# First expert's first step ahead of the gate, another order at the end of cross attention, and unread products in TensorE's gaps there

## The diff under test

It has four parts. The groups of the first step's hidden layer all run in the cross attention block, and ScalarE does the gelus of the first two of them there; for this `hf` and `hh` take the memory of `x1` and `q2s`. In the experts block the low parts of step 0 stand ahead of the gate's choice, those of step 1 are interleaved with it, the exp comes after step 0's gelus, the gate's turn comes one step later, and the first two `add`s come after the low parts of steps 2 and 3. The end of cross attention has another order on ScalarE and VectorE, and the memset of the gate's tile is done by GpSimd in that block. TensorE gets five products `keep_busy` that nobody reads, between its turns and products there.

```diff
@@ memory
+            x1 = lsb("x1", [P, NT, D])
+            w.hf, w.hh = x1[:].rearrange("p (c t) d -> p c (t d)", c=HID // P), q2s[:, 0:2, :, :]
...
@@ cross attention, GpSimd
                 residual(B - 1)
+                pool.memset(w.selw[:], 0.0).then_inc(w.zeroed, 1)
...
@@ cross attention, ScalarE
+                def first_gelu(ch):
+                    if ch == 0:
+                        act.wait_ge(w.loaded[0], 48)
+                        act.wait_ge(s["q_tile"], B * T)
+                        act.wait_ge(s["x1bo"], B)
+                    act.wait_ge(w.hidden_ps, ch + 1)
+                    act.activation(w.hf[:, ch, :], psum[:, ch, :], ACT.Gelu_apprx_tanh,
+                                   bias=w.b1[:, 0, ch:ch + 1]).then_inc(w.gelu, 1)
+                    act.activation(w.hh[:, 0, ch, :], psum[:, ch, :], ACT.Gelu_apprx_tanh,
+                                   bias=w.b1[:, 0, ch:ch + 1]).then_inc(w.gelu_high, 1)
+
                 finish(B - 1, CU)
                 at2_T(0)
-                finish(B - 1, CU + 1)
                 at2_T(1)
                 at2_T(2)
+                finish(B - 1, CU + 1)
                 finish(B - 1, CU + 2)
                 finish(B - 1, CU + 3)
                 root2(0)
+                root2(1)
                 at2_T(3)
-                root2(1)
                 x2_T(0)
                 root2(2)
                 x2_T(1)
                 root2(3)
+                act.activation(mx_spare[:], epsc[:], ACT.Gelu_apprx_tanh).then_inc(s["warm"], 1)
                 x2_T(2)
+                first_gelu(0)
                 x2_T(3)
+                first_gelu(1)
...
@@ cross attention, VectorE
                 sums2(0)
+                sums2(1)
                 for u in range(CU + 3, CU + CLEAD):
                     finish(B - 1, u)
-                sums2(1)
                 hat2(0)
                 sums2(2)
                 hat2(1)
                 sums2(3)
+                hat2(2)
                 low2(0)
-                hat2(2)
                 hat2(3)
...
@@ cross attention, TensorE
+                def keep_busy(columns):
+                    pe.matmul(psum[:, bankO, 0:columns], ident[:], c["wq2"][:, 0:columns // P, :], start=True, stop=True)
+
                 finish(B - 1, CU + 4)
+                keep_busy(4 * P)
+                keep_busy(4 * P)
                 turn_at2(3)
+                keep_busy(3 * P)
                 cross_out(3)
                 turn_x2(0)
+                keep_busy(4 * P)
+                logits(0)
                 turn_x2(1)
-                logits(0)
+                keep_busy(4 * P)
                 logits(1)
                 turn_x2(2)
                 first_hidden(0)
...
                 first_hidden(1)
                 logits(3)
+                first_hidden(2)
+                first_hidden(3)
...
@@ experts, ScalarE
-                act.wait_ge(s["gate_step"], 3)
-                act.activation(pr[:], pr[:], ACT.Exp).then_inc(s["gate_exp"], 1)
...
-                hidden(0, 0)
+                hidden(0, 0, range(2, C))
+                act.wait_ge(s["gate_step"], 3)
+                act.activation(pr[:], pr[:], ACT.Exp).then_inc(s["gate_exp"], 1)
                 hidden(0, 1)
+                hidden(0, 2)
                 act.wait_ge(s["sel_ps"], 1)
                 act.activation(selS[:], psum[:, SEL_BANK, :], ACT.Copy).then_inc(s["selS"], 1)
-                for k in range(2, HEAD):
+                for k in range(3, HEAD):
                     hidden(0, k)
...
@@ experts, VectorE
                     if step[0] in MEANWHILE:
-                        low_chunk(0, 0, MEANWHILE.index(step[0]))
+                        low_chunk(0, 1, MEANWHILE.index(step[0]))
...
                 link(v.tensor_tensor(pr[:], pr[:], per_tile(m[:]), ALU.subtract))
+                low(0, 0)
                 choose(v, link, s["gate_exp"], pr, left, hit, sel, m, w.order, per_tile, all_tiles)
...
-                for k in range(1, HEAD):
-                    slot(0, k)
+                for k in range(2, HEAD):
+                    low(0, k)
+                for k in range(2, HEAD):
+                    add(0, k - 2)
...
@@ experts, TensorE
-                for c in range(2, C):
-                    hidden(0, 0, c)
-
...
+                slot(0, 1)
                 for c in range(C):
-                    hidden(0, 1, c)
+                    hidden(0, 2, c)
                     if c == C - 1:
                         turn_sel()
-                    down(0, 0, c)
-                for k in range(2, HEAD):
+                    down(0, 1, c)
+                for k in range(3, HEAD):
                     slot(0, k)
```

## The computation

```python
x = _layernorm(x + _L0_attn_ref(x, ...))
x = _layernorm(x + _L0_xattn_ref(x, ctx_1024, ...))     # out @ wo.T + bo is its last step
x = _layernorm(x + _L0_ffn_ref(x, ...))

def _L0_ffn_ref(x, Wg, bg, W1, b1, W2, b2):
    gate_probs = softmax(x @ Wg + bg)
    _, top_idx = top_k(gate_probs, 2)
    expert_mask = one_hot(top_idx, 8).sum(-2)
    selected = gate_probs * expert_mask
    selected = selected / (selected.sum(-1, keepdims=True) + 1e-08)
    h = gelu(einsum('bsf,efh->bseh', x, W1) + b1)
    expert_out = einsum('bseh,ehf->bsef', h, W2) + b2
    return einsum('bsef,bse->bsf', expert_out, selected)
```

## The kernel as it stood

| | before |
|---|---|
| time, median of 3 runs | 728.41 us (728.16 to 730.49) |
| time of the profiled execution | 725.53 us |
| its span | 723.8 us |
| TensorE busy | 665.4 us, 92% |
| ScalarE busy | 563.5 us, 78% |
| VectorE busy | 551.8 us, 76% |
| GpSimd busy | 345.8 us, 48% |

### One profiled run, no edit

How to read it: one execution, slowest core, us unless ns; L and a number is a source line. 1 busy time by engine, 2 the same in 40 slices (tenths; PEclk the granted TensorE clock), 3 DMA queues, 4 the chain that set the end, 5 groups by cost and what they waited for, 6 DMA issues and landing times. The chain is left out here.

```text
span 723.8 us, 16269 instructions
## 1 busy us (share of the span) xinstructions
PE 665.4 (92%) x5628; PEld 494.1 (68%) x5628; DVE 551.8 (76%) x1351; ACT 563.5 (78%) x875; POOL 345.8 (48%) x344
## 2 busy tenths in 40 slices
PE   4889999999999999999998788999689999999993
PEld 1356666676666766667677546888668888888882
DVE  5667777778777787777887498886765887787877
ACT  3668778788887888878865578998478999999993
POOL 4537766777667776777778413225000332133300
PEclk9989999999999999999999999999869999999997
DMA  3799999999999999999992200000004122122101
GB/s 127 297 376 356 392 389 401 400 386 403 393 394 383 380 393 384 381 393 372 394 376 106 60 1 1 1 0 1 1 1 149 65 83 87 30 87 87 58 0 59
DMA packets 34433, 156.48 MB, mean 216 GB/s; under 512 B 5995, under 2 KB 12447, under 8 KB 16959
## 3 DMA queue, kind: packets, MB, share of 16 engines
q1 hardware_dynamic: 33503, 154.56, 56.2%
q10 hardware_dynamic: 864, 1.05, 0.5%
HBM read 83.04 MB, written 72.56 MB: 215 GB/s over the span
## 5 line engine op out<-in xcount | busy, mean ns | idle before, releaser
L305 POOL TENSOR_SCALAR neg<-neg,nmax 128x512 f32<-128x512 f32 x128 | 214.2, 1674 | 98.0 <-DVE nmax L471 95.0
L471 DVE CUSTOM_DVE_ANT_0 neg<-psum,bd 128x512 f32<-128x512 f32 x256 | 175.4, 689 | 78.3 <-PE psum L624 76.3
L370 ACT ACTIVATE staged<-psum 128x1024 f32<-128x1024 f32 x121 | 124.3, 1027 | 54.6 <-PE psum L610 48.4
L377 ACT ACTIVATE probT<-psum 128x512 f32<-128x512 f32 x256 | 149.8, 597 | 17.2 <-PE psum L632 15.2
L632 PE MATMUL psum<-ident,neg 128*128 128x128 f32 x1024 | 155.3, 274 | 2.5 <-POOL neg L305 2.1
L632 PEld LDWEIGHTS psum<-ident,neg 128*128 128x128 f32 x1024 | 126.6, 141 | 30.6 <-issue 8.0
L624 PE MATMUL psum<-ksz,qus 128*128 128x512 f32 x256 | 135.5, 529 | 0.0
L1525 DVE TENSOR_TENSOR hl<-hf,hh 128x512 fp32r<-128x512 f32 x128 | 93.8, 738 | 37.9 <-ACT hh L1474 35.3
L1470 ACT ACTIVATE hf<-psum,b 128x512 f32<-128x512 f32 x128 | 88.2, 689 | 12.5 <-PE psum L1621 5.5
L1474 ACT ACTIVATE hh<-psum,b 128x512 fp32r<-128x512 f32 x128 | 87.3, 682 | 0.0
L610 PE MATMUL psum<-pos,qvs 32*128 32x512 f32 x256 | 64.6, 509 | 17.3 <-issue 10.6
(11 more groups left out here) (169 smaller groups left out, 1080.5 us busy)
## 6 DMA issues: line engine op xcount, KB each, us to landing
bd_rows<-staged SPq DMA_DIRECT2D x64, 1026.0 KB, 6.8
bd<-bd_rows SPq DMA_DIRECT2D x64, 1024.0 KB, 10.0
share<-gate_rows SPq DMA_DIRECT2D x8, 1024.0 KB, 4.7
bd_rows<-staged SPq DMA_DIRECT2D x64, 64.1 KB, 7.6
w<-in_w SPq DMA_DIRECT2D x16, 256.0 KB, 3.0
out<-final SPq DMA_DIRECT2D x4, 256.0 KB, 2.2
wst<-in_wst SPq DMA_DIRECT2D x1, 520.0 KB, 6.8
xr<-in_x SPq DMA_DIRECT2D x2, 256.0 KB, 5.4
```

The source lines that it names most:

```text
L305: pool.tensor_scalar(neg[:, n % NEGS, :], neg[:, n % NEGS, :], nmax[:, n % NEGS:n % NEGS + 1], None, ALU.subtract).then_inc(s_sub, 1)
L370: act.activation(staged[:, 2 * hp:2 * hp + 2, r, 1:ROW], psD, ACT.Copy).then_inc(s_row, 1)
L377: act.activation(probT[:, blk % 2, n % 4, :, :], psT[n % 2].rearrange("p (j i) -> p j i", j=QB), ACT.Exp, scale=-1.0).then_inc(s_exp, 1)
L471: v.tensor_tensor_reduce(neg[:, n % NEGS, :], psA[n % 2], bd[:, h % RING, n % QB, :], -SCALE, HUGE, ALU.add, ALU.min, nmax[:, n % NEGS:n % ...
```

## Forecast, written ahead of the run

TensorE's steady experts stream was taken to set the end, so gain comes from reaching it earlier: 6.6 us sooner at twenty groups, less about one microsecond, gives 728.4 - 5.6 = 722.8 us, range 720.3 to 728.6.

## Measured

Run time went down by 1.4%.

| | before | after |
|---|---|---|
| time, median | 728.28 us (728.0 to 730.49, 4 runs) | 718.76 us (716.23 to 720.14, 4 runs) |
| ratio | | 0.9859, 95% interval 0.9829 to 0.9889 |
| time of the profiled execution | 725.53 us | 719.11 us |
| its span | 723.8 us | 717.3 us |
| TensorE busy | 665.4 us | 664.7 us |

The account below looks back on a forecast made before the run.

Parts of the forecast that it names:

- the point where twenty groups of products are done: In the experts block: 20 groups done near 542.5 us instead of near 549.1, 6.6 us sooner.
- one microsecond off for a fall of the clock: Taken off the 6.6 us: in the gate's part the clock may fall again, and unread products may fail to hold it.
- Where TensorE sets the end: Experts' steady stream: 620 products in 140 us, 0.226 us each; gain only from how early it is reached and work already done.
- The clock stays at full: End of cross attention: if TensorE's clock holds, turns and logits behind x2 cost half, some 3 us less.
- The fear that it would fall again in the gate's part: Gate's part of the experts block: TensorE idle some 2.5 us and half busy eight more, so its clock may fall.
- The last norm's x2 is complete 1.1 us earlier: End of cross attention: a batch's sums fill VectorE's 1.82 us idle, less about 0.7 us the last reciprocal slips.
- The experts start near 525.5 us: Experts' first product, before at 528.59: earlier x2 and some 3 us from the clock, less 1.4 for two added groups.
- Twenty of the experts' 256 groups of three products are done near 542.5: Experts block: gate's VectorE links last until about 540 us, its turn until 541.5, twenty groups done near 542.5.

## Looking back

### Why the prediction was wrong

The forecast was 722.8 us, 5.6 us below the kernel before, with a range of 720.3 to 728.6; the kernel took 718.76 us, 9.5 us below the kernel before. The direction and the mechanism held. What failed is the size of the sum: the forecast had 6.6 us up to the point where twenty groups of products are done, which measured 8.4, and it then took one microsecond off for a fall of the clock that did not come.

The main cause of the measured outcome is TensorE's clock at the end of cross attention. In the kernel before it fell to half at 515 to 518 us and came back at 536 to 539; in the changed kernel it stays at full there. The changed kernel with its five unread products (work of TensorE whose result nobody reads) taken out ran with the clock at half again, took 725.18 us against 729.42 (ratio 0.9946 where the change has 0.9859), and its part behind the front was 4.8 us longer in the trace (215.8 against 211.0 us, counted from the same instruction in both, VectorE's reciprocal for the third tile of the last batch). That is more than half of the 8.5 us that the change saves there. At half clock a group of three products takes 1.28 us, at full 0.68. The mean granted clock over the whole kernel was 0.972 to 0.984 in the four executions of the changed kernel and 0.964 to 0.976 in the four without the unread products. With unread products and new order but the old experts block the ratio was 0.9899; with the products alone 0.998, and with the order alone 0.997. So the two work as a pair: in their traces neither kept the clock up by itself, and only with both did the experts start 5.4 us earlier.

Point by point:

- Where TensorE sets the end, at 0.226 us a product: held. The experts' stream has the same 620 products in 140 us, and what changed is how early it is reached.
- The clock stays at full: held, though the forecast named only the unread products as what would hold it and did not weigh that they depend on the order of the other engines. The fear that it would fall again in the gate's part did not come true: 1.00 in every row from 512 to 560 us. So the one microsecond taken off the sum for it was wrong. The fear had a ground, though: with the old experts block, where TensorE waits 2.92 us for ScalarE's gelu behind the gate's exp, the clock did dip there (0.83 and 0.60 at 530 to 536).
- The last norm's x2 is complete 1.1 us earlier, by 1.82 us of filled idle time less 0.7 us by which the last tile's reciprocal slips: mis-sized. That reciprocal did not slip, it comes 5.58 us behind the third tile's (511.90 - 506.32), 5.60 before. x2's last normalising begins 14.43 us behind the third tile's reciprocal (520.75 - 506.32) against 16.37 (520.70 - 504.33), 1.9 us earlier. What was not weighed is ScalarE's new order, which copies the turned heads of batches 1 and 2 earlier; that this made room for the whole 1.8 us is argued from the timeline and was not run alone. The 14.43 us itself stands in every trace with the new order but the one whose clock fell early, also in the changed kernel without unread products, so it is the order's and not the clock's.
- The experts start near 525.5 us, 3.1 us earlier: 3.9 measured. The forecast's own terms, 1.1 from x2 and 3 from the clock less 1.4 for two more groups of products, make 2.7 and not 3.1. Measured they are 1.9, 3.5 (7.89 us from x2's last normalising to the experts' start in the kernel before, 4.42 with unread products and new order but the old experts block) and 1.5.
- Twenty of the experts' 256 groups of three products are done near 542.5, that is 17.0 us behind the start. Measured: the twentieth begins 15.3 us behind it (542.03 - 526.71) and takes 0.68, so 16.0; 20.5 was the figure of the kernel before (549.1 - 528.6). The last VectorE instruction of the gate ends 12.7 us behind the start (539.45) where the forecast had 14.5, but TensorE's turn of its result then takes 2.46 us where it had 1.5, and ends 15.4 us behind the start instead of 16.0. The last group follows 0.6 us later instead of 1.0. So this part was costed one microsecond too long in all.
- So the sum of 6.6 us should have been 8.4 (44.8 less 36.4 us from the third tile's reciprocal to twenty groups done), and nothing should have been taken off it. That makes 719.9 us from 728.3, already below the range.
- The 1.1 us left to the medians' 9.5 were not traced to a cause. They lie within the interval of the ratio (8.1 to 12.5 us), and the front, which the change leaves alone, is run with a clock that dips at other places each time (0.66 at 440 to 444 us in the changed kernel's trace, 1.00 in that of before).

The work moved ahead of the gate is the smaller part. Set against the kernel with unread products and the new order, it takes the stretch from the experts' first product to the end from 194.6 to 190.6 us, and puts two groups of products ahead of that start (18.85 to 20.39 us): 2.5 us net. Both kernels reach the experts with the clock at full, but only the one without the moved work dips behind, so a part of the 2.5 is the clock's too and was not told apart. Where the clock falls, the worth of this part is not settled: the kernel with the order alone and the changed kernel without unread products are 4.1 us apart in the traces (219.9 and 215.8), but in the first the clock fell some 6 us earlier; by the ratios (0.997 and 0.9946) they are 1.8 us apart. The parts overlap, so their worths taken one at a time don't add up to the whole. The changed kernel has one more table load of ScalarE; each of the loads took 1.28 us in the traces, and the extra one stands in a place where ScalarE had waited before. The Trainium skill, page ScalarE: Activation LUTs, section What ACT_TABLE_LOAD costs, gives about 1283 ns for a load, and the traces agree.

### What to carry to other kernels

Read the granted clock of the stretch ahead of a dense stream as well as the busy share: where it is half, a group of three products costs 1.28 us here instead of 0.68, and a few unread products in the waits can be worth more than moving work ahead (4.8 against 2.5 us here, in the traces). They are worth it only if the clock really stays up until the dense stream begins, so look at that row after each try: here the same five products were worth 0.3 us in one order of the other engines (219.5 and 219.2 in the traces) and 6.4 in another (219.9 and 213.5; about 5.2 by the ratios). Take profiled executions apart from a fixed instruction behind the untouched front before you compare them, since here that instruction came anywhere between 503.2 and 508.6 us, in eight traces with the same front.

### What the runs showed that I had not expected

- The busy time of TensorE in the rows did not tell when the clock falls. With two more unread products in the old order TensorE was busy 3.00 and 2.47 of 3 us at 515 to 521, and the clock fell within the next three microseconds. With the new order and fewer products it was busy 2.69 and 2.87 of 3 at 518 to 524, and the clock stayed at 1.00. What tells the two apart was not found.
- An unread product of 512 columns of plain float32 is recorded as two instructions; two such products took 1.88 us at the full clock, where a group of three rounded ones takes 0.68.
- The part of the program ahead of the change differed by up to 5.4 us between executions (VectorE's reciprocal for the third tile of the last batch at 503.17 in one trace and at 508.56 in another), with a clock of 0.66 at 440 to 444 us in one and of 1.00 in another.
